# Graph attention and mean aggregation on one core: block 49, the padding block, left out of the two projections, and block 0 loaded by itself

### Which function is being tuned?

```python
# N = 6250 nodes, F = 256, 8 heads of 32, 100000 edges sorted by dst
q = (x @ Wq); k = (x @ Wk); v = (x @ Wv)
e = einsum('ehd,ehd->eh', k[src], q[dst]) / sqrt(256)
a = exp(e - segment_max(e, dst)) ; a = a / segment_sum(a, dst)
x1 = LN(x + LN(rst + ffn(rst)))   # rst = LN(segment_sum(v[src] * a, dst) + x)
out = LN(x1 + relu(segment_mean(x1[src], dst) @ W.T + b))
```

### What was edited?

The padding block 49 is no longer loaded, projected to keys and values, stored, or projected to queries; a memset writes zeros in its three query planes and stands in for one count of the semaphore `q_lows`. The load of chunk 0 is split: block 0 comes first, by a transfer of its own with its own semaphore, then the key and value weights in two transfers, then blocks 1 to 4. The last store carries one block where it carried two.

```diff
--- before.py
+++ after.py
@@ -111,7 +111,7 @@
         e = Shared(nc, top)
         e.x, e.xT, e.edges, e.wqkv, e.ln_g, e.ln_b = x, xT, edges, wqkv, ln_g, ln_b
         e.w1, e.b1, e.alpha, e.w2, e.b2, e.wT, e.bl, e.out = w1, b1, alpha, w2, b2, wT, bl, out
-        e.kv_rows = nc.dram_tensor("kv_rows", (NODES_PAD, 2 * F), F32).ap()
+        e.kv_rows = nc.dram_tensor("kv_rows", (WINS * P, 2 * F), F32).ap()
         e.x1_rows = nc.dram_tensor("x1_rows", (WINS * P, F), F32).ap()
         e.edge_rows = nc.dram_tensor("edge_rows", (TILES_PAD, 2 * P), I32).ap()
         e.sorted_pairs = nc.dram_tensor("sorted_pairs", (TILES_PAD * P, 2), I32).ap()
@@ -189,7 +189,7 @@
 
 def front(nc, e):
 
-    assert WINS_PAD % QB == 0 and CHUNKS % 2 == 0 and Q_SCALE == 2.0 ** -4
+    assert WINS_PAD % QB == 0 and WINS == WINS_PAD - 1 and CHUNKS % 2 == 0 and Q_SCALE == 2.0 ** -4
     with ExitStack() as ctx:
         ed = e.ed
         scratch = e.sb("scratch", [P, 3 * 2 * SLOTS_TAB], F32, ctx)
@@ -280,6 +280,7 @@
         e.q_w_in = e.sem("q_w_in")
         falls_d = e.sem("falls_d")
         consts = e.sem("consts")
+        first_xt_in = e.sem("first_xt_in")
         xt_in = [e.sem("xt_in0"), e.sem("xt_in1")]
         projected = e.sem("projected")
         kv_copied = e.sem("kv_copied")
@@ -475,9 +476,9 @@
             def load(c):
 
                 wait(sp, projected, (c - 1) * QB)
+                lo, hi = max(c * QB, 1), min((c + 1) * QB, WINS)
                 for k in range(FC):
-                    sp.dma_start(e.xt[:, c * QB:(c + 1) * QB, k, :],
-                                 xT_v[:, c * QB:(c + 1) * QB, k, :]).then_inc(xt_in[c % 2], 16)
+                    sp.dma_start(e.xt[:, lo:hi, k, :], xT_v[:, lo:hi, k, :]).then_inc(xt_in[c % 2], 16)
 
             def store(c, lo, hi):
                 sp.wait_ge(kv_copied, c * QB + hi)
@@ -488,7 +489,9 @@
                 if c + 2 < CHUNKS:
                     load(c + 2)
 
-            sp.dma_start(w_kv, e.wqkv.rearrange("(c p) n -> p c n", p=P)[:, :, 0:2 * F]).then_inc(w_in, 16)
+            sp.dma_start(e.xt[:, 0, :, :], xT_v[:, 0, :, :]).then_inc(first_xt_in, 16)
+            for k in range(FC):
+                sp.dma_start(w_kv[:, k, :], e.wqkv[k * P:(k + 1) * P, 0:2 * F]).then_inc(w_in, 16)
             load(0)
             sp.dma_start(ed[:], e.edges.rearrange("(p t) c -> p t c", p=TROWS)).then_inc(edges_in, 16)
             sp.dma_start(tile_next[0:TROWS - 1, :], e.edges.rearrange("(p t) c -> p t c", p=TROWS)
@@ -525,7 +528,7 @@
             chunk(7)
             chunk(8)
             store(9, 0, LAST_STORE)
-            store(9, LAST_STORE, QB)
+            store(9, LAST_STORE, QB - 1)
             sp.wait_ge(tables_out, 112)
 
         @block.gpsimd
@@ -836,7 +839,7 @@
                 act.activation(end_key[:, n // 2, (n % 2) * half:(n % 2 + 1) * half], bank[:, 0:half],
                                ACT.Copy).then_inc(tab_a, 1)
                 copy(31 + n, 32 + n)
-            copy(35, WINS_PAD)
+            copy(35, WINS)
 
         @block.tensor
         def _(pe):
@@ -846,7 +849,9 @@
 
                 for w in range(lo, hi):
                     c, m = w // QB, w % QB
-                    if m == 0:
+                    if w == 0:
+                        pe.wait_ge(first_xt_in, 16)
+                    if w == 1 or w > 1 and m == 0:
                         pe.wait_ge(xt_in[c % 2], 16 * FC * (c // 2 + 1))
                     wait(pe, kv_copied, w - 1)
                     for k in range(FC):
@@ -941,7 +946,7 @@
                     mm = pe.matmul(bank[:, 0:half], e.ones[:], flat[:, n * half:(n + 1) * half], start=True, stop=True)
                 mm.then_inc(tab_pe, 1)
 
-            pe.wait_ge(w_in, 16)
+            pe.wait_ge(w_in, 16 * FC)
             project(0, 5)
             pe.wait_ge(falls_d, 6)
             pe.matmul(ps_flag[0:1, 0:1], e.descents[:], e.row_ones[:], start=True,
@@ -968,7 +973,7 @@
             turn_slots()
             project(24, 30)
             spread_end_keys()
-            project(30, WINS_PAD)
+            project(30, WINS)
 
 
 def edge_laps(eng, turn):
@@ -1267,7 +1272,7 @@
             stage_lap(0, 0)
             stage_lap(0, 1)
             stage_lap(0, 2)
-            for w in range(WINS_PAD):
+            for w in range(WINS):
                 if w == STORE_FREE:
                     act.wait_ge(e.kv_stored[0], 16 * CHUNKS // 2)
                     act.wait_ge(e.kv_stored[1], 16 * CHUNKS // 2 + 16)
@@ -1279,8 +1284,8 @@
                 if w % 6 == 5 and w < 42:
                     measure_hot(*ahead(0, 0, w // 6, 0))
                     mark_hot(*ahead(0, 0, w // 6, 0))
-            act.wait_ge(q_lefts, WINS_PAD)
-            act.activation(q_plane(WINS_PAD - 1, 1), q_left[:, (WINS_PAD - 1) % BANKS], ACT.Copy).then_inc(q_mids, 1)
+            act.wait_ge(q_lefts, WINS)
+            act.activation(q_plane(WINS - 1, 1), q_left[:, (WINS - 1) % BANKS], ACT.Copy).then_inc(q_mids, 1)
             copy_turned(0, 0, 0)
             mark_first(0, 0)
             act.wait_ge(cleared, 2)
@@ -1439,13 +1444,15 @@
                 dve.tensor_tensor(q_plane(w, 2), q_left[:, w % BANKS], q_plane(w, 1), ALU.subtract).then_inc(q_lows, 1)
 
             dve.memset(spread[:], 0.0).then_inc(cleared, 1)
-            for w in range(WINS_PAD):
+            for w in range(WINS):
                 dve.wait_ge(q_highs, w + 1)
                 dve.scalar_tensor_tensor(q_left[:, w % BANKS], q_bank(w), Q_SCALE, q_plane(w, 0), ALU.mult,
                                          ALU.subtract).then_inc(q_lefts, 1)
                 if w:
                     take_low(w - 1)
-            take_low(WINS_PAD - 1)
+            dve.wait_ge(q_highs, WINS)
+            dve.memset(e.nodes[:, (WINS + 1) * NW:(WINS + 2) * NW], 0.0).then_inc(q_lows, 1)
+            take_low(WINS - 1)
             dve.wait_ge(q_lows, WINS_PAD)
             dve.memset(kv[:, :, :, RW - 1:RW], 1.0).then_inc(cleared, 1)
             dve.wait_ge(cleared, 2)
```

### What did one profiled run look like?

The page is one execution under the profiler, slowest core; times in us unless marked ns, Lnnn a source line. Parts: engine busy times, 40 slices in busy tenths (PEclk is TensorE's granted clock), DMA queues, the critical chain, the costliest instruction groups (busy, mean ns, idle before and its releaser), DMA issues. The chain is left out here.

```text
span 2606.4 us, 53040 instructions
## 1 busy us (share of the span) xinstructions
PE 2089.3 (80%) x10262; PEld 1506.0 (58%) x10263; DVE 1766.9 (68%) x3834; ACT 1407.9 (54%) x3612; POOL 1601.7 (61%) x1695
## 2 busy tenths in 40 slices
PE   8989999989989998996999995666665666666565
PEld 3566666656656666664888884444444444444443
DVE  5388888878888887885899996344444444444443
ACT  3566666666666666664555453444444444444443
POOL 2157777777777777771111114777777777777774
PEclk9999999999999999998999997788788778878887
DMA  7757887877777777772111112334333433333332
GB/s 205 238 169 239 246 239 238 245 239 240 239 239 235 247 240 229 238 239 81 33 36 36 36 44 65 106 108 113 111 110 110 113 111 111 110 113 111 111 111 84
DMA packets 168539, 401.96 MB, mean 154 GB/s; under 512 B 38860, under 2 KB 73915, under 8 KB 168351
## 3 DMA queue, kind: packets, MB, share of 16 engines
q0 software_dynamic: 106496, 328.31, 42.8%
q1 hardware_dynamic: 61855, 71.39, 8.9%
HBM read 370.86 MB, written 28.72 MB: 153 GB/s over the span
## 5 line engine op out<-in xcount | busy, mean ns | idle before, releaser
L1157 POOL DMA_INDIRECT kv<-kv_rows,stage x832 | 789.5, 949 | 333.7 <-issue 254.1
L1744 POOL DMA_INDIRECT r_buf<-x_rows,r_stage x784 | 745.9, 951 | 243.4 <-issue 221.8
L1888 PE MATMUL ps_mean<-r_buf,nodes 128*128 x1664 | 561.1, 497 | 385.1 <-SPq L1687 309.4
L1888 PEld LDWEIGHTS ps_mean<-r_buf,nodes 128*128 128x128 f32 x1664 | 390.2, 245 | 538.0 <-issue 472.1
L1825 DVE TENSOR_TENSOR nodes<-nodes,ps_mean 128x256 f32 x832 | 350.5, 421 | 492.0 <-PE ps_mean L1888 390.6
L1521 PE MATMUL ps_sum<-kv,hot_m 128*128 128x265 f32 x1664 | 525.9, 410 | 43.4 <-DVE ps_sum L1395 33.6
L1215 ACT ACTIVATE nodes<-ps_sum x832 | 327.5, 394 | 327.9 <-PE ps_sum L1521 220.9
L1767 ACT ACTIVATE nodes<-iota_f,neg_loc 128x128 f32<-128x128 f32 x832 | 264.8, 389 | 315.8 <-PE ps_mean L1888 309.5
L1505 PE MATMUL ps_q<-nodes,hot_t 128*128 x2496 | 370.3, 280 | 32.9 <-issue 25.2
L1505 PEld LDWEIGHTS ps_q<-nodes,hot_t 128*128 128x128 bf16 x2496 | 239.5, 96 | 192.9 <-issue 106.0
L1302 DVE TENSOR_TENSOR kv<-kv,ps_q 128x512 f32<-128x512 f32 x416 | 273.9, 679 | 105.3 <-PE ps_q L1505 102.5
(11 more groups left out here) (265 smaller groups left out, 2295.4 us busy)
## 6 DMA issues: line engine op xcount, KB each, us to landing
loc_all<-loc_rows SPq DMA_DIRECT2D x52, 512.0 KB, 5.7
kv<-kv_rows,stage POOLq DMA_INDIRECT x832
r_buf<-x_rows,r_stage POOLq DMA_INDIRECT x784, 2.7
kv_rows<-nodes SPq DMA_DIRECT2D x9, 1280.0 KB, 5.8
nodes<-in_xT SPq DMA_DIRECT2D x20, 320.0 KB, 7.3
x_all<-in_x SPq DMA_DIRECT2D x24, 256.0 KB, 2.7
x_rows<-x_all POOLq DMA_DIRECT2D x24, 256.0 KB, 2.6
out<-nodes SPq DMA_DIRECT2D x49, 96.0 KB
```

Of the source, the lines that this page charges most:

```text
L1157: pool.indirect_dma_start(out=kv[:, place(par, g), j, 0:2 * F], out_offset=None, in_=e.kv_rows[:, :], in_offset=bass.IndirectOffsetOnAxis( ...
L1744: pool.indirect_dma_start(out=r_buf[:, at * F:(at + 1) * F], out_offset=None, in_=e.x1_rows[:, :], in_offset=bass.IndirectOffsetOnAxis(ap= ...
L1888: pe.matmul(ps_sum[:, g % 2, j, :], hot[:, g % 2, j, :], r_buf[:, bass.ds(at * F, F)], start=True, stop=True).then_inc(summed, 1)
```

### How fast was the old version?

| what | before |
|---|---|
| median of 3 runs | 2606.82 us |
| the profiled execution, its own time | 2607.99 us |
| its span in the profile | 2606.4 us |
| TensorE busy (share of the span) | 2089.3 us (80%) |
| GpSimd busy | 1601.7 us (61%) |
| VectorE busy | 1766.9 us (68%) |
| ScalarE busy | 1407.9 us (54%) |
| gathers of the attention, L1157, x832 | 789.5 us, 949 ns each |
| gathers of the mean, L1744, x784 | 745.9 us, 951 ns each |

### What happened to the run time?

New time over old: 0.998, so close to no change.

| what | before | after |
|---|---|---|
| median of 21 runs each | 2605.24 us | 2599.97 us |
| range | 2602.18 to 2610.26 | 2598.59 to 2602.61 |
| ratio, 95% interval | | 0.998 (0.9974 to 0.9986) |
| span of the profiled execution | 2606.4 us | 2598.3 us |

The kernel is 5.3 us faster by the medians; the interval is 3.6 to 6.8 us (2605.24 times 0.0014 and 0.0026).

The account below looks back on a forecast made before the run. It took TensorE's chain through the key/value and query projections, to 157.74 us, as the bound before gathers set the pace. Terms 1.7 + 0.9 - 0.2 + 2.2 = 4.6 us gave 2602.2 us, between 2599.6 and 2606.0.

Parts of the forecast that it names:

- TensorE's chain through the first 158 us: First 158 us: projections wait 8.24 us for x, run almost without a gap to 111 us, then query projections until 157.74 us.
- The key and value block: TensorE's projections up to 111 us: one block fewer, copies ending 1.71 us apart, saves 1.7 us.
- The query block less the memset: Query projections, 113.6 to 155.9 us: one block fewer saves 0.9 us; the memset on VectorE gives back some 0.2 us.
- The start: First loads: block 0 ahead starts near 6 us instead of 8.24 and passes at the slow matmul rate; saves 2.2 us.
- way to a slower kernel: More issues delay blocks 1 to 4, TensorE idles and stays slow, gathers after 184 us lose 8 us: 2610 us; slower 0.07.
- GpSimd's stop: GpSimd has its ten places filled by 157.74 us, stands still 17.67 us, goes on at 184.45 us when sums free one.
- What is gained before the gathers go on reaches the end whole: Before 184.45 us: gathers set the pace from there, so the earlier gain, 4.6 us in sum, should reach the end whole.
- what the first gather gains is absorbed: First gather on GpSimd: what it alone gains vanishes in the 17.67 us of idle time; the smaller last store is absorbed.

### Why the prediction held, and where its terms were off

It forecast 2602.2 us, 4.6 us faster than the median of 2606.82 that it knew; the medians of 21 runs are 2605.24 before and 2599.97 after, 5.3 us faster (3.6 to 6.8). The 2599.97 us lie only 0.4 us above the lower end of its range: of the 2.2 us between forecast and result, 1.6 are the median before, which came out lower with more runs, and 0.7 a larger gain. It gave 0.6 to a change within 5.2 us and 0.33 to more; 5.3 us lies on that line, so the result does not decide between the two.

The main cause is TensorE's chain through the first 158 us: it starts earlier because block 0 and the weights are all that it waits for, and it has one key and value block and one query block less to make. Two profiled executions with the split loads and five with the old ones give the head start: block 4 is copied at 16.13 and 17.02 us against 19.80, 20.51, 18.85, 19.45 and 19.18, mean against mean 3.0 us. From there to the last copy 2.1 us are gone (91.22 to 89.14), and from there to the last query plane 0.8 us (46.72 to 45.93). The sum, 5.9 us, lies in the interval of the measured 3.6 to 6.8.

Point by point:

- The key and value block, put at 1.7 us. Right: the copies stay 1.71 us apart, and the stretch behind block 4 is 2.1 us shorter. That is a little more than one block, and not chance alone: two traces without the block take 89.14 and 89.23 us there, four with it and without added products 90.95 to 91.25. Some 0.15 us arise at the first block of the last chunk, whose load is one block smaller (1.77 us from the copy before it, against 1.80 to 2.04); the rest is not placed.
- The query block less the memset, put at 0.9 - 0.2 us. Right as a sum: 0.8 us in the pair of traces, 0.7 with the missing block alone. Nine more query blocks cost 7.76 us up to the last plane, 0.86 each, and the kernel 6.4 us (3.4 to 8.1).
- The start, put at 2.2 us, with block 0 "near 6 us". This term was too small. Block 0 began at 5.55 and 5.20 us, and block 4 was 3.0 us earlier on average, 3.7 us in the profiled pair. TensorE did fall idle behind block 0, for 0.9 to 1.5 us, which the prediction had named as its way to a slower kernel. But the lead was not smaller for it: the first matmul too is 3.0 us earlier on average (5.38 against 8.37), and from it to the copy of block 4 the split loads take 10.6 and 11.8 us, the old ones 10.4 to 11.6. With the split loads alone the kernel was 2.9 us faster, from 4.4 faster to 0.3 slower: their share of the gain is seen in the trace up to 155 us, but its time by itself is not shown clear of zero.
- GpSimd's stop. The prediction has the ten places for gathered rows filled by 157.74 us; in the trace it issues until 166.78 (184.45 less 17.67). The idle time and the restart were read rightly, so the sum does not change.
- What is gained before the gathers go on reaches the end whole, and what the first gather gains is absorbed. Both fit. With the first gather put off by 8.66 us the kernel took 2607.44 against 2606.12 us, between 0.8 us faster and 3.9 slower. With six more products at the head of the stage (10.3 us, and 13.5 by its end) it took 12.1 us more (8.1 to 15.4). These intervals are wide: of the 13.5 us at least 8.1 arrive, but that all of them do is not shown.
- The other half of the way to a slower kernel, that the gathers behind 184 us meet their waits in a worse phase and lose 8 us. No run shows the 8 us, and it did not come. From the restart to the last gather of the attention the seven profiled executions (before, after, and one each of the five experiments) take 991.7 to 994.4 us, the kernel after 993.1 and the kernel before 994.4.

Why the profiled pair differs by 8.1 us and the medians by 5.3: at block 4 the pair is 0.7 us further apart than the averages, and another 1.7 us come in between the clearing of the banks and the restart of the gathers, where no work was removed. In that stretch the kernel before takes 26.7 us and the six other executions 24.3 to 25.4. The two that never fell to the granted clock of 0.50 there take 24.3; with about 3, 7, 7 and 10 us at it the others take 25.3, 25.1, 25.3 and 25.4, and before, with about 7, takes 26.7. So the low clock adds about 1 us, and why it added more in before is not shown; there it lay on the first sums, from 178 to 184 us. A change of 5 us can't be read off one pair of traces of this kernel; it needs the stages one by one, or many runs.

The Trainium skill, "TensorE: Matmul & The Clock Gate", Part 1, says that the engine is throttled by default, that activity releases it, and that the number of slow matmuls differs from run to run of one kernel. The traces agree: with the same loads the slow spacing ended 3.3 us after the first weight load in one execution (9.05 to 12.38) and 5.8 us in another (8.21 to 14.02).

### What carries over to other kernels?

Follow the chain from the change to the point where another engine takes over the pace, and count each term only up to there: here the gate was the last query plane, not the last store, although the store releases the first gather in the trace. Padding that is a whole tile of work on the pacing engine costs its full share, so zeros by a memset of 0.38 us are the better padding. Load the smallest set that lets the pacing engine begin (one block and the weights) ahead of everything else, and weigh it by several executions, since the start moves by more than 1 us on its own.

### What did the runs show of the hardware?

- TensorE's clock fell behind a short wait. With six more products at the head, TensorE made seven small transposes up to 40.87 us, stood 2.65 us for a load, and then had a granted clock of 0.50 (1.2 GHz) from 44 to 46 us. In the kernel before the same transposes and a wait of 1.1 us for the same load left it at 1.00 (2.4 GHz). The longer load wait cost about 1.5 us itself and about as much again in slow products, 3.2 us together.
- At the very start the granted clock reads 1.00 in the windows from 8 us on while the weight loads stand 0.85 us apart, twice the 0.43 us of later. The spacing is also 0.85 us where the column reads 0.50 (44 to 46 us, with six more products), so at the start the spacing, and not the column, tells the rate.
- Behind the clearing of the banks the granted clock fell to 0.50 for about 3 to 10 us in five of seven executions and not at all in two, and the stretch up to the restart of the gathers took 25.1 to 26.7 us in the five and 24.3 in the two.
- The arrival of the first loads varies by itself: with the old loads the first matmul, which waits for them, came at 8.24, 9.23, 7.70, 9.08 and 7.61 us in five executions.
